# Entry to the last stage of a fused transformer: earlier counts of pairs, places in two halves, a choice of experts in PSUM, five filler products

**Trace summary.** One profiled execution on the slowest core, in us unless ns is written; L12 is line 12 of the kernel. 1 busy time (PEld: TensorE's weight loads), 2 busy tenths in 40 slices (PEclk: granted clock), 3 DMA queues, 4 the chain that ended last, 5 costly groups with the idle time before them and its releaser, 6 DMA issues.

```text
span 1158.7 us, 21041 instructions
## 1 busy us (share of the span) xinstructions
PE 945.0 (82%) x7166; PEld 635.6 (55%) x7166; DVE 835.1 (72%) x2078; ACT 648.0 (56%) x1143; POOL 465.2 (40%) x446
## 2 busy tenths in 40 slices
PE   5868810478987999789879999998988997957997
PEld 3653310454545677345445666665654556536996
DVE  6786699866887675467888999999847885622443
ACT  4424567955653345556558778785646654213553
POOL 5500000001220001435469999998311233473555
PEclk9888965688999999899988999999979998987999
DMA  8000000037000000000000000000000000024431
GB/s 290 1 1 1 1 0 0 1 119 227 2 1 1 1 1 2 1 2 1 2 1 1 2 0 0 0 0 1 1 1 2 1 2 1 27 104 116 113 103 34
DMA packets 24233, 33.76 MB, mean 29 GB/s; under 512 B 3484, under 2 KB 20389, under 8 KB 23888
## 3 DMA queue, kind: packets, MB, share of 16 engines
q1 hardware_dynamic: 20720, 26.20, 7.4%
q0 software_dynamic: 3424, 6.38, 1.6%
HBM read 18.34 MB, written 15.98 MB: 30 GB/s over the span
## 4 chain that ended last, share of the span: by engine, by line
PE 34%; DVE 28%; issue 8%; ACT 4%; POOL 3%; DVEq 0%; DMA 0%; POOLq 0%; ACTq 0%
DVE big L850 7%; DVE hq L845 7%; PE psum L619 5%; PE psum L2540 5%; PE psum L1602 3%; POOL rows L2410 3%; DVE big L2199 2%; PE psum L2556 2%; ACT psum L2048 2%; PE psum L573 2%; PE psum L1619 2%; DVE big L854 2%; DVE tmp L1838 1%; DVE psum L1838 1%; DVE psum L1850 1%
## 5 line engine op out<-in xcount | busy, mean ns | idle before, releaser
L845 DVE TENSOR_REDUCE hq<-psum 128x16 f32<-128x1024 f32 x96 | 114.6, 1221 | 83.4 <-PE psum L573 45.5
L2122 POOL TENSOR_TENSOR big<-big 128x512 f32<-128x512 f32 x128 | 128.6, 1043 | 7.0 <-ACT big L1878 7.0
L2048 ACT ACTIVATE psum<-big,tmp 128x512 f32<-128x512 f32 x128 | 85.0, 686 | 19.5 <-DVE big L2199 16.9
L2199 DVE SCALAR_TENSOR_TENSOR big<-big,tmp,psum 128x512 f32<-128x512 f32 x128 | 90.4, 744 | 4.5 <-ACT psum L2048 1.3
L735 ACT ACTIVATE big<-psum 128x1024 f32<-128x1024 f32 x64 | 62.0, 1021 | 54.7 <-PE psum L603 54.7
L2727 DVE SCALAR_TENSOR_TENSOR big<-psum,big 128x128 f32<-128x128 f32 x118 | 36.0, 348 | 72.6 <-issue 44.0
L850 DVE RECIPROCAL big<-psum 128x256 f32<-128x256 f32 x48 | 84.0, 1750 | 5.2 <-PE psum L619 4.9
L483 POOL TENSOR_TENSOR big<-big,w_const 128x256 f32<-128x256 f32 x32 | 24.0, 750 | 153.4 <-PE psum L619 146.0
L1516 PE MATMUL psum<-f_downT,tmp 128*128 128x128 f32 x192 | 25.2, 296 | 68.0 <-DVE tmp L1399 68.0
L2132 POOL TENSOR_TENSOR big<-big 128x1024 f32<-128x1024 f32 x32 | 75.2, 2361 | 12.0 <-DVE big L2199 12.0
L2420 POOL DMA_INDIRECT out<-big x59 | 57.9, 982 | 50.6 <-issue 29.8
(11 more groups left out here) (336 smaller groups left out, 2638.5 us busy)
## 6 DMA issues: line engine op xcount, KB each, us to landing
rows<-pad SPq DMA_DIRECT2D x1, 7670.0 KB, 33.5
big<-rows SPq DMA_DIRECT2D x59, 130.0 KB, 2.1
tmp<-in_pack_f SPq DMA_DIRECT2D x1, 2050.5 KB, 9.6
w_f<-in_pack_f SPq DMA_DIRECT2D x1, 1280.0 KB, 12.4
tmp<-in_pack_once SPq DMA_DIRECT2D x1, 960.0 KB, 7.0
out<-big POOLq DMA_INDIRECT x59
X<-in_x SPq DMA_DIRECT2D x1, 768.0 KB, 5.2
w_a<-in_pack_a SPq DMA_DIRECT2D x3, 256.0 KB, 7.9
```

What stands on the lines that cost most here:

```text
L845: dve.tensor_reduce(nm, psum[:, 1 + 2 * t:3 + 2 * t, :].rearrange("p c (r l k) -> p (c r) l k", r=2, k=SK), AX.X, ALU.max, negate=True).th ...
L2048: act.activation(bank(EX_BANK + h % 2), ssum[t][:, h * 512:(h + 1) * 512], ACT.Exp, bias=shift2[:, t * NH2 + h:t * NH2 + h + 1]).then_inc( ...
L2122: ins = pool.tensor_tensor(ssum[t][:, h * 512:(h + 1) * 512].rearrange("p (i j) -> p i j", i=ROWS2), st[:, 0, h, 0:ROWS2].unsqueeze(2).to_ ...
L2199: dve.scalar_tensor_tensor(out=ew[t][:, blk], in0=ssum[t][:, blk], scalar=best2[:, t, h, 7:8], in1=bank(EX_BANK + h % 2), op0=ALU.is_ge, o ...
```

**Starting point.**

| what | value |
|---|---|
| median of three runs | 1159.92 us (1155.78 to 1160.05) |
| the profiled execution | 1160.51 us, span 1158.7 us |
| busy share of the span: TensorE, VectorE, ScalarE, GpSimd | 82%, 72%, 56%, 40% |
| TensorE busy in 1030 to 1040 us, and in 1040 to 1050 us | 0.00 us, 0.48 us |
| TensorE busy in 1080 to 1159 us (the blocks) | 71.04 of 79.00 us |
| granted clock in 1040 to 1050, 1050 to 1060, 1060 to 1080 us | 0.50, 0.74, 1.00 |
| VectorE: `gate_column` (three operations) | 0.40 + 0.42 + 0.42 us |
| VectorE: places of one half (product, sum), the cast | 0.62 + 0.62 us, 0.18 us |
| VectorE: `eq3 * rev` in the first and the second `largest` | 1.37 us, 0.43 us |
| GpSimd: start of a scatter to the start of the next | 1.26 or 1.27 us |

**Reference program.**

```python
xt = x.reshape(-1, 128)
scores = softmax(xt @ gate_w.T)
_, idx = top_k(scores + gate_bias, 2)
weights = take_along_axis(scores, idx, axis=1)
y = zeros_like(xt)
for e in range(8):
    gate_e = sum(where(idx == e, weights, 0.0), axis=1)
    y = y + gate_e[:, None] * ((silu(xt @ w1[e].T) * (xt @ w3[e].T)) @ w2[e].T)
z = silu(xt @ sw1.T) * (xt @ sw3.T) @ sw2.T
return x + (y + z).reshape(shape)
```

**Patch.** Four things are edited. `counts`, `firsts` and `places` each move ahead in TensorE's queue, and one gate column moves ahead of the counts in VectorE's. The places are made and released in two halves of 16 tiles, so that GpSimd waits for one half at a time. The scratch of the choice (`eqp`, `mxp`, `firstp`, `pidp`) and `base3` lie in PSUM bank 5 and no longer in SBUF. TensorE does five products of 128x256 whose result nobody reads, once GpSimd has come to its last two scatters.

```diff
@@ -2292,14 +2292,12 @@
         prob3 = f3.take(N_TILES * E3).rearrange("p (t e) -> p t e", e=E3)
         bias3 = f3.take(N_TILES * E3).rearrange("p (t e) -> p t e", e=E3)
         eq3 = [f3.take(N_TILES * E3).rearrange("p (t e) -> p t e", e=E3) for _ in range(2)]
-        which3 = [f3.take(N_TILES) for _ in range(2)]
-        mx3, sum3, rec3, lo3, hi3, pid3, place3f = (f3.take(N_TILES) for _ in range(7))
+        mx3, second3, sum3, rec3, lo3, hi3, place3f = (f3.take(N_TILES) for _ in range(7))
         place3 = f3.take(N_TILES).bitcast(U32)
         M3 = f3.take(N_TILES * PAIRS3, BF16).rearrange("p (t k) -> p t k", k=PAIRS3)
         pm3 = [f3.take(16 * PAIRS3).rearrange("p (t k) -> p t k", k=PAIRS3) for _ in range(2)]
         D3 = f3.take(N_TILES * PAIRS3).rearrange("p (t k) -> p t k", k=PAIRS3)
         pre3 = [f3.take(16 + N_TILES + 1) for _ in range(2)]
-        base3 = f3.take(N_TILES)
         nb3, st3, en3, st128 = (f3.take(2) for _ in range(4))
         nb3i = f3.take(2).bitcast(I32)
         ge3, oh3 = f3.take(60), f3.take(60)
@@ -2401,10 +2399,13 @@
                         pool.wait_ge(S("f3_y"), g - 1)
                     pool.tensor_tensor(hid3[2 * (g % 2) + e], sil3[e], up3[e], ALU.mult).then_inc(S("f3_hid"), 1)
-            pool.wait_ge(S("f3_m"), 5)
             pool.wait_ge(S("ld_rows"), 64)
             pool.wait_ge(S("f3_pad"), 3)
             for t in range(N_TILES):
+                if t % 16 == 0:
+                    pool.wait_ge(S("f3_m"), 5 + t // 16)
+                if t == N_TILES - 2:
+                    pool.sem_inc(S("f3_near"), 1)
                 if t % GT == 0:
                     pool.wait_ge(S("f3_x"), t // GT + 1)
                 pool.indirect_dma_start(dram["rows3"], bass.IndirectOffsetOnAxis(place3[:, t:t + 1], 0),
@@ -2469,16 +2470,19 @@
             def places():
-                pe.wait_ge(S("f3_m"), 4)
-                pe.matmul(bank(6)[0:1, 448:508], W["f3_lohi"][0:PAIRS3, :], oh3[0:PAIRS3, :], start=True, stop=True)
                 for h in range(2):
+                    if h:
+                        pe.wait_ge(S("f3_m"), 4)
+                        pe.matmul(bank(6)[0:1, 448:508], W["f3_lohi"][0:PAIRS3, :], oh3[0:PAIRS3, :], start=True, stop=True)
+                    else:
+                        pe.wait_ge(S("f3_m"), 3)
                     pe.matmul(bank(5 + h)[:, 0:16 * PAIRS3], tri16,
                               M3[:, 16 * h:16 * h + 16, :].rearrange("p t k -> p (t k)"), start=True, stop=False,
                               skip_group_check=True)
                     ins = pe.matmul(bank(5 + h)[:, 0:16 * PAIRS3], ones28[0:PAIRS3, :],
                                     D3[0:PAIRS3, 16 * h:16 * h + 16, :].rearrange("p t k -> p (t k)"),
                                     start=False, stop=True, skip_group_check=True)
-                ins.then_inc(S("f3_lg"), 1)
+                    ins.then_inc(S("f3_lg"), 1)
             up(0, 0)
             f3_turn(pe, 1)
@@ -2494,13 +2498,13 @@
             up(1, 0)
             up(1, 1)
             down(0)
+            counts()
             up(2, 0)
+            firsts()
             up(2, 1)
-            counts()
+            places()
             down(1)
-            firsts()
             up(3, 0)
-            places()
             up(3, 1)
             down(2)
             for g in range(4, N_GROUPS):
@@ -2512,8 +2516,12 @@
-            pe.wait_ge(S("f3_m"), 6)
+            pe.wait_ge(S("f3_m"), 7)
             pe.wait_ge(S("f3_x"), N_GROUPS)
+
+            pe.wait_ge(S("f3_near"), 1)
+            for _ in range(5):
+                pe.matmul(bank(3)[:, 0:2 * P], ident, W["f3_s1"], start=True, stop=True)
             words = {}
             def weights_at(j, k):
@@ -2618,26 +2626,29 @@
                 step(dve.tensor_reduce(sum3[:, sl], prob3[:, sl, :], AX.X, ALU.add))
                 step(dve.reciprocal(rec3[:, sl], sum3[:, sl]))
                 step(dve.tensor_tensor(prob3[:, sl, :], prob3[:, sl, :], bc(rec3[:, sl]), ALU.mult))
+
+                eqp = bank(5)[:, 256:512].rearrange("p (t e) -> p t e", e=E3)
+                mxp, firstp, pidp = (bank(5)[:, 32 * i:32 * i + 32] for i in range(3))
                 step(dve.tensor_tensor(bias3[:, sl, :], prob3[:, sl, :], gbias3[:, :].unsqueeze(1).to_broadcast([P, n, E3]),
                                        ALU.add))
                 rev = W["f3_exp"].unsqueeze(1).to_broadcast([P, n, E3])
                 def largest(which):
-                    step(dve.tensor_reduce(mx3, bias3, AX.X, ALU.max))
-                    step(dve.tensor_tensor(eq3[0], bias3, bc(mx3), ALU.is_equal))
-                    step(dve.tensor_tensor(eq3[0], eq3[0], rev, ALU.mult))
-                    step(dve.tensor_reduce(which, eq3[0], AX.X, ALU.max))
-
-                largest(which3[0])
-                step(dve.tensor_tensor(eq3[0], rev, bc(which3[0]), ALU.is_equal))
-                step(dve.scalar_tensor_tensor(out=bias3, in0=eq3[0], scalar=-3e38, in1=bias3, op0=ALU.mult, op1=ALU.add))
-                largest(which3[1])
-                step(dve.tensor_tensor(lo3, which3[0], which3[1], ALU.max))
-                step(dve.tensor_tensor(hi3, which3[0], which3[1], ALU.min))
-                step(dve.scalar_tensor_tensor(out=pid3, in0=lo3, scalar=-3.0, in1=lo3, op0=ALU.add, op1=ALU.mult))
-                step(dve.scalar_tensor_tensor(out=pid3, in0=pid3, scalar=-0.5, in1=hi3, op0=ALU.mult, op1=ALU.subtract))
-                dve.tensor_tensor(M3[:, sl, :], pid3[:, sl].unsqueeze(2).to_broadcast([P, n, PAIRS3]),
+                    step(dve.tensor_reduce(mxp, bias3, AX.X, ALU.max))
+                    step(dve.tensor_tensor(eqp, bias3, bc(mxp), ALU.is_equal))
+                    step(dve.tensor_tensor(eqp, eqp, rev, ALU.mult))
+                    step(dve.tensor_reduce(which, eqp, AX.X, ALU.max))
+
+                largest(firstp)
+                step(dve.tensor_tensor(eqp, rev, bc(firstp), ALU.is_equal))
+                step(dve.scalar_tensor_tensor(out=bias3, in0=eqp, scalar=-3e38, in1=bias3, op0=ALU.mult, op1=ALU.add))
+                largest(second3)
+                step(dve.tensor_tensor(lo3, firstp, second3, ALU.max))
+                step(dve.tensor_tensor(hi3, firstp, second3, ALU.min))
+                step(dve.scalar_tensor_tensor(out=pidp, in0=lo3, scalar=-3.0, in1=lo3, op0=ALU.add, op1=ALU.mult))
+                step(dve.scalar_tensor_tensor(out=pidp, in0=pidp, scalar=-0.5, in1=hi3, op0=ALU.mult, op1=ALU.subtract))
+                dve.tensor_tensor(M3[:, sl, :], pidp.unsqueeze(2).to_broadcast([P, n, PAIRS3]),
                                   W["f3_pair"].unsqueeze(1).to_broadcast([P, n, PAIRS3]), ALU.is_equal)\
                     .then_inc(S("f3_m"), 1)
@@ -2669,6 +2680,7 @@
             for a in pre3:
                 step(dve.memset(a[0:PAIRS3, 0:17], 0.0))
             gates()
+            gate_column(0, lo3)
             K = slice(0, PAIRS3)
             dve.wait_ge(S("f3_lg"), N_GROUPS + 1)
@@ -2682,24 +2694,25 @@
             dve.wait_ge(S("f3_lg"), N_GROUPS + 2)
             step(dve.tensor_copy(st3[K, 0:1], bank(6)[K, 480:481]))
             step(dve.tensor_scalar(st128[K, 0:1], st3[K, 0:1], float(P), None, ALU.mult))
+            base3 = bank(5)[:, 128:128 + N_TILES]
             step(dve.tensor_scalar(base3[K, :], pre[K, 16:16 + N_TILES], st128[K, 0:1], None, ALU.add))
             dve.tensor_tensor(D3[K, :, :], base3[K, :].unsqueeze(2).to_broadcast([PAIRS3, N_TILES, PAIRS3]),
                               ident[K, 0:PAIRS3].unsqueeze(1).to_broadcast([PAIRS3, N_TILES, PAIRS3]), ALU.mult)\
                 .then_inc(S("f3_m"), 1)
             dve.wait_ge(S("f3_m"), 2)
-            step(dve.tensor_tensor(en3[K, 0:1], st3[K, 0:1], nb3[K, 0:1], ALU.add))
+            step(dve.tensor_tensor(en3[K, 0:1], bank(6)[K, 480:481], nb3[K, 0:1], ALU.add))
             step(dve.tensor_scalar(ge3[K, :], W["f3_blk"][K, :], st3[K, 0:1], None, ALU.is_ge))
             dve.scalar_tensor_tensor(out=oh3[K, :], in0=W["f3_blk"][K, :], scalar=en3[K, 0:1], in1=ge3[K, :],
                                      op0=ALU.is_lt, op1=ALU.mult).then_inc(S("f3_m"), 1)
-            gate_column(0, lo3)
+            add(0)
             gate_column(1, hi3)
-            add(0)
-            dve.wait_ge(S("f3_lg"), N_GROUPS + 3)
             for h in range(2):
-                step(dve.tensor_tensor(pm3[h], M3[:, 16 * h:16 * h + 16, :],
+                half = slice(16 * h, 16 * h + 16)
+                dve.wait_ge(S("f3_lg"), N_GROUPS + 3 + h)
+                step(dve.tensor_tensor(pm3[h], M3[:, half, :],
                                        bank(5 + h)[:, 0:16 * PAIRS3].rearrange("p (t k) -> p t k", k=PAIRS3), ALU.mult))
-                step(dve.tensor_reduce(place3f[:, 16 * h:16 * h + 16], pm3[h], AX.X, ALU.add))
-            dve.tensor_copy(place3, place3f).then_inc(S("f3_m"), 1)
+                step(dve.tensor_reduce(place3f[:, half], pm3[h], AX.X, ALU.add))
```

(1 more changed line is left out.)

**Forecast.** The prediction took the chain from the choice of pairs through counts and places into GpSimd's 32 serial scatters as the bound. An earlier first scatter (5.9 us) plus fillers (1 us) took 6.9 us off 1159.9: 1153.0 us, range 1149.5 to 1157.0.

**After the run.** The edit hardly moved the run time (-0.45%).

The changed kernel takes 1153.89 us (median of five runs, 1153.03 to 1155.13); the kernel before took 1160.05 us in the same series. The ratio is 0.9955, with a 95% interval of 0.9935 to 0.9974: 6.2 us less. The profiled execution took 1154.79 us, with a span of 1153.0 us.

A forecast was written before the change was run, and what follows sets the result against it.

The forecast's parts named there:

- The counts: Pair counts on TensorE, taken right behind the first shared `down`: there at about 990.8 us, 3.3 us gained.
- From the counts to the places: VectorE's 11.0 us from counts to cast's end: a gate column and the other half's work drop out, 8.4 us left.
- From the places to the first scatter: GpSimd's start behind VectorE's cast: taken as unchanged at 0.3 us, first scatter near 999.4 us.
- the 5.9 us forecast: Start of GpSimd's first scatter: near 999.4 us, 5.9 us earlier, bringing everything behind it forward.
- The scratch in PSUM: Choice of pairs on VectorE: may save up to 1.5 us there, but gives nothing, since TensorE's `down` ends last.
- the column's 1.3 us: One gate column on VectorE: 1.3 us moved into its idle time ahead of the counts, so the first half no longer waits.
- The halves: Places on VectorE: the first half no longer waits for the other half's product and sum, 1.3 us.
- The fillers: Unread TensorE products while the last scatters are issued: delay nothing, may raise the clock sooner; one or two us, counted 1.
- The feared outcome: TensorE left at half clock for some 15 blocks instead of four, about 1 us each: 1165 us; slower had chance 0.03.
- The total: Whole kernel: 5.9 + 1 = 6.9 us off 1159.9, or 1153.0 us.

**Why the prediction was right, and where its steps missed.**

**The main cause.** The time is set by when GpSimd starts its first scatter; all 32 follow at a fixed pace, and from the first scatter to the end it is 153.26 us before and 153.04 after. The first scatter moved forward by 5.17 us against the stage's start (VectorE's row sum for the softmax), and the kernel fell from 1160.05 to 1153.89 us. The largest part is TensorE's order, above all that the counts of pairs are taken ahead of two shared steps: with that order alone put back VectorE gets the counts 3.45 us later, the first scatter comes 3.18 us later, and the kernel takes 1156.81 us, in a series in which the kernel before took 1158.69. Making the places in halves is worth 2.01 us at the first scatter (1156.24 us with all at once), and the scratch in PSUM 0.96 us (1154.84 us with it in SBUF). These three are not terms of a sum. Each was undone alone in a kernel that kept the rest, so what two parts bring only together is counted twice, and GpSimd's later wait for the places takes 0.69 us back. The gate column (three VectorE operations for one of a token's two expert weights) that moved ahead of the counts was not undone alone; the trace has it 1.35 us long.

**The counts, forecast 3.3 us earlier: right.** VectorE gets them 3.39 us earlier against the stage's start. They begin where the shared `down` ends, and that did not move.

**From the counts to the places, forecast 2.6 us shorter: right in size (2.47), by other terms.** The forecast was one gate column and one half's product and sum off the path. Both are (1.35 and 1.3 us). Two more terms, neither foreseen, nearly cancel. The scan over the counts takes 1.05 and not 1.75 us, as it no longer runs beside a GpSimd product: 0.6 us gained up to the next copy. Before the change the two overlapped:

```profile
993.89 1.26 POOL L2402 TENSOR_TENSOR big<-big 128x512 f32<-128x512 f32 x1 [0.45 <-ACT big L2568]
```

```profile
994.31 1.75 DVE L2678 TENSOR_TENSOR big<-big 28x33 f32<-28x33 f32 x5
```

The second gate column now does run beside one, and its first operation takes 1.24 us, where it took 0.43 before the change and 0.41 with the old order on TensorE: 0.8 us lost. After the change:

```profile
994.98 1.26 POOL L2400 TENSOR_TENSOR big<-big 128x512 f32<-128x512 f32 x1 [0.79 <-ACT big L2576]
```

That product ends at 996.24 us, and the VectorE operation that began at 995.28 ends at 996.52. The Trainium skill's SBUF — State Buffer, in "SBUF: two separate sides", says that a VectorE operation with two SBUF inputs and a GpSimd operation that reads SBUF exclude each other for a whole instruction. The trace agrees: the operation that began in the middle of the product ended 0.28 us after it.

**From the places to the first scatter: missed.** The forecast took this step as unchanged, at 0.3 us. It went from 0.32 to 1.01 us, because GpSimd's wait for the places now stands behind its waits for the loads. With only this wait put first again it is 0.33 us. Why the place of the wait costs this is open. It is the whole of the 0.7 us by which the first scatter fell short of the 5.9 us forecast.

**The scratch in PSUM, forecast to give nothing: missed by 1.0 us.** The forecast was that the faster choice saves VectorE up to 1.5 us but no time, and the step that failed is its reason, "TensorE's `down` ends last there". That is so for the counts, which start at the same place with the scratch in SBUF. But the same change puts a gate column between the choice and VectorE's copy. With the scratch alone put back in SBUF the choice ends 1.9 us later, the column runs into a GpSimd product, and VectorE and not TensorE is then the last to be ready: the copy comes 1.0 us later. The forecast gave the column's 1.3 us to VectorE's idle time ahead of the counts, and without the faster choice that idle time is too short for it.

**The halves, forecast 1.3 us: too small, 2.01 measured.** The forecast had only VectorE's work on the second half, 1.3 us. With all places released at once VectorE also waits for TensorE's products of both halves: it idled for 0.73 us. Of that, 0.5 us came from a product that took 1.53 and not 1.02 us while the clock fell (granted 0.58 on average from 996 to 998 us, 1.00 before), which may not be so in each execution. Without it the halves would be worth some 1.5 us, an estimate from these two numbers.

**The fillers, forecast to give 1 us while the last scatters are issued: missed in place and in worth.** They ran at 1027.70 to 1030.10 us, right behind the shared part, while the 31st scatter, before which the signal stands in GpSimd's queue, starts at 1038.25. GpSimd's queue had run ahead of the scatters. The last thing it waited for was the last shared add, which the 29th scatter needs and which TensorE waits for too. That add ends at 1027.50 us, and the signal is recorded at 1027.5:

```profile
1026.81 0.69 DVE L2672 TENSOR_TENSOR big<-X,psum 128x512 f32<-128x512 f32 x1 [1.10 <-PE psum L2454]
```

```profile
L2408 POOLq EVENT_SEMAPHORE  x1: 17/17/17, 1027.5 to 1027.5; - x1
```

With the old order on TensorE, and with the places made all at once, the fillers again start 0.20 and 0.21 us behind the end of this add (at 1029.20 and 1031.06), whichever scatter is then running. The Trainium skill's TensorE: Matmul & The Clock Gate, in "Architectural detail: the array is 16× 32×32, not 1× 128×128", gives GpSimd's queue a depth of 8. The traces come near it but not to it: at the signal 30 scatters had been handed over, eight of them behind the running one in the changed kernel and nine with the old order on TensorE. The measurement decides, and it was the add and not the queue's depth that set the moment.

Without the fillers the kernel takes 1153.13 us, and the first six blocks take 8.49 us against 8.39, so they are worth nothing that the runs show. With the same products started by the landing of the 29th scatter, 1.95 us ahead of the blocks, it was 8.25 us. The feared outcome, some 15 blocks at half clock, did not come either: the granted clock was 0.50 up to 1048 us and 0.98 from 1048 to 1050, where the first block starts at 1044.06.

**The total.** 6.9 us were forecast and 6.2 measured in the medians. The two spans differ by 5.7 us: 5.17 at the stage's entry, 0.31 because the profiled execution came to the stage earlier, and 0.22 behind the first scatter. Only the 5.17 us are shown to be the change's. That 6.9 came so near 6.2 is thus in part luck: the forecast lent the fillers a microsecond that they do not give and left out the 0.69 us of the wait, while the earlier arrival and the last 0.22 us, which nothing in the change accounts for, filled up part of it; within the 5.17 us the scan and the held-up gate column, neither foreseen, nearly cancelled. The forecast gave a gain of over 0.5% a chance of 0.66. By the ratio it is 0.45%, with an interval of 0.26 to 0.65%, so on which side of 0.5% it lies is not settled. The time that the first six blocks take differs from trace to trace, 8.25 to 9.23 us over the eight kernels, with fillers and without; why is open.

**What to carry to other kernels.**

When one engine's serial queue feeds a long chain elsewhere, find the small product at the head of that chain and put it ahead of work that has slack: here 0.95 us of counts and the two small steps behind them, moved ahead of shared products, moved everything behind them by 3.2 us. Before saying that a speed-up lies off the path, look at what else the same change puts into the slack: the idle time that was to hide a slower choice was also to hide the gate column, and it was too short for both. A signal that is to mark the progress of GpSimd's DMA work has to be raised by the DMA's completion and not by an instruction in the queue, which runs ahead: here the fillers started 10.55 us before the scatter that they were to start with.

**What the runs showed of the hardware.**

- An increment of a semaphore that stands before the 31st of 32 indirect DMAs in GpSimd's queue was recorded at 1027.5 us, as the last wait ahead of it was met; that DMA began to be processed at 1038.25 us. Eight handed-over DMAs then stood behind the running one, and nine in the kernel with the old order on TensorE.
- The same VectorE operation over 128x256 took 0.41 to 0.43 us by itself and up to 1.24, 1.37 and 1.49 us beside a GpSimd product of 1.26 to 1.85 us when its inputs lay in SBUF. With one of them in PSUM it took 0.43 us at the same moment, and GpSimd's third product, which ran beside the choice in both kernels, took 1.27 us and not 1.44.
- The place of one wait among those ahead of an indirect DMA moved its start by 0.7 us (1.01 and 0.33 us behind the release). The cause inside the queue stays open.
- After TensorE had been idle for 11.63 us the clock stood at 0.50. Five products that ended 1.95 us ahead of the first block brought it to 1.00, and it was back at 0.50 with the first blocks, so that the first block's four products took the same 2.07 us as without.
